# Returning the last two expert slots of a mixture-of-experts stage through TensorE instead of through memory

**Profiler page.** One profiled execution on the slowest core, in us unless ns is written; L12 is line 12 of the kernel. 1 busy time (PEld: TensorE's weight loads), 2 busy tenths in 40 slices (PEclk: granted clock), 3 DMA queues, 4 the chain that ended last, 5 costly groups with the idle time before them and its releaser, 6 DMA issues.

```text
span 195.2 us, 3843 instructions
## 1 busy us (share of the span) xinstructions
PE 163.8 (84%) x1102; PEld 144.0 (74%) x1103; DVE 101.1 (52%) x305; ACT 106.7 (55%) x295; POOL 86.6 (44%) x91
## 2 busy tenths in 40 slices
PE   5689998999999996977935699999999999999200
PEld 5678886999988896766925569887898788898200
DVE  1777456599487999998654013323233133233013
ACT  0567939843577787693360036665656556655200
POOL 4323987672324446847887002432323324234402
PEclk9999999999999999999995769999999999999955
DMA  4899999999930000000111120111112111110054
GB/s 91 272 331 387 347 234 196 201 204 140 284 113 0 0 0 17 31 14 2 58 41 55 41 55 17 42 39 51 37 41 58 31 36 41 37 35 4 0 173 150
DMA packets 23830, 19.04 MB, mean 98 GB/s; under 512 B 3157, under 2 KB 19954, under 8 KB 23813
## 3 DMA queue, kind: packets, MB, share of 16 engines
q1 hardware_dynamic: 21536, 16.62, 35.6%
q0 software_dynamic: 1248, 2.12, 3.4%
q10 hardware_dynamic: 1029, 0.08, 0.4%
HBM read 11.45 MB, written 7.82 MB: 99 GB/s over the span
## 4 chain that ended last, share of the span: by engine, by line
PE 60%; DVE 17%; DMA 8%; issue 4%; POOL 4%; ACT 3%; DVEq 1%; SPq 1%; ACTq 0%; POOLq 0%
PE bank L1302 11%; PE bank L1016 9%; PE bank L1019 9%; PE bank L1017 8%; PE bank L1290 6%; PE bank L1239 4%; PE bank L1090 4%; PE bank L1165 3%; POOL dispatched L469 3%; DVE nM L806 3%; DMA CTX<-in_ctx_dram 3%; DMA PR<-returned 2%; DVE PR L816 2%; DVE RS L822 2%; PE bank L1081 2%
## 5 line engine op out<-in xcount | busy, mean ns | idle before, releaser
L505 POOL DMA_INDIRECT returned<-WS x23 | 22.6, 980 | 54.8 <-ACT WS L695 54.8
L994 DVE TENSOR_TENSOR HC<-SG,bank 128x256 f32<-128x256 f32 x46 | 17.3, 418 | 46.7 <-ACT SG L679 41.9
L450 POOL TENSOR_TENSOR PR<-PR,RI 128x1232 f32<-128x1232 f32 (+1 forms) x8 | 17.5, 2188 | 17.7 <-DVE RI L824 17.7
L1302 PE MATMUL bank<-W,HC 128*128 x184 | 24.6, 276 | 0.8 <-ACT HC L685 0.8
L1302 PEld LDWEIGHTS bank<-W,HC 128*128 128x128 f32 x184 | 22.4, 191 | 3.4 <-issue 1.6
L1016 PE MATMUL bank<-W_hi,XT_hi 128*128 x46 | 20.7, 449 | 0.8 <-DVE XT_lo L983 0.8
L1165 PE MATMUL bank<-VO,early 128*128 128x128 f32 (+1 forms) x160 | 20.2, 276 | 0.0
L1165 PEld LDWEIGHTS bank<-VO,early 128*128 128x128 f32 (+1 forms) x160 | 18.9, 192 | 0.0
L610 ACT ACTIVATE early<-bank 128x384 f32<-128x384 f32 (+2 forms) x24 | 11.4, 491 | 13.5 <-PE bank L1151 12.9
L1025 PE MATMUL bank<-identf 128*128 128x128 f32 x74 | 14.0, 370 | 5.6 <-DVE row_of L977 3.6
L1017 PE MATMUL bank<-W_hi,XT_lo 128*128 x46 | 18.5, 401 | 0.0
(11 more groups left out here) (161 smaller groups left out, 353.9 us busy)
## 6 DMA issues: line engine op xcount, KB each, us to landing
dispatched<-padrow SPq DMA_DIRECT2D x1, 2340.0 KB, 29.3
dispatched<-padrow SPq DMA_DIRECT2D x1, 2275.0 KB, 17.7
W<-in_L_ffn_w_dram SPq DMA_DIRECT2D x2, 1024.0 KB, 13.2
WS<-dispatched SPq DMA_DIRECT2D x23, 65.0 KB, 1.8
WS<-in_L_ffn_w_dram SPq DMA_DIRECT2D x2, 512.0 KB, 9.1
VO<-in_L_ffn_w_dram SPq DMA_DIRECT2D x2, 512.0 KB, 11.3
PR<-returned SPq DMA_DIRECT2D x4, 256.0 KB, 3.5
X<-in_x_dram SPq DMA_DIRECT2D x2, 256.0 KB, 4.7
```

Of the source, the lines that this page charges most:

```text
L450: nc.gpsimd.tensor_tensor(v, v, RI[:, u, h0:H].unsqueeze(2).to_broadcast([P, H - h0, J]), ALU.mult).then_inc(probs_ready, 1)
L505: gp.indirect_dma_start(returned[:, :], bass.IndirectOffsetOnAxis(RT[:, k, D:D + 1].bitcast(U32), 0), YO[:, k, :], None, bounds_check=RETU ...
L994: nc.vector.tensor_tensor(HH[:, u, cs], SG[:, u, cs], UP[u][:, cs], ALU.mult).then_inc(he_ready, 1)
L1302: last = nc.tensor.matmul(DP[:, 0:D], HT[:, u, c, :], W2[:, bass.ds(e, 1), c * P:(c + 1) * P].rearrange("p a f -> p (a f)"), start=c == 0, ...
```

**Starting point.**

| | before |
|---|---|
| median of 3 runs (lowest, highest) | 196.98 us (196.4, 199.18) |
| the profiled execution | 196.97 us |
| span of the profile | 195.2 us |
| mean granted TensorE clock | 0.947 |
| busy PE / VectorE / ScalarE / GpSimd | 84% / 52% / 55% / 44% |

**Reference program.**

```python
x = x + tanh(g_xattn[0]) * xattn_with_parallel_ffn(layernorm(x), ctx_1024)
h = layernorm(x)                                  # 1024 tokens x 128
probs = softmax(h @ gate_w + gate_b)              # 8 experts
top_w, top_idx = top_k(probs, 2);  top_w = top_w / sum(top_w)
out_e = (silu(h @ w1[e]) * (h @ w3[e])) @ w2[e]   # for each expert e, 128 -> 512 -> 128
x = x + tanh(g_ffn[0]) * sum_over_2_choices(top_w * out_e)
```

**Change tried.** The scatter, the reading back and the additions are rearranged.

- Slots 0 to 20 are scattered as before. For the last two slots VectorE compares each row's token number (destination shifted right by one) with a table of all 1,024 token numbers, giving a 128x1024 one-hot matrix per slot in `SEL`; TensorE multiplies it with `YO`, 8 products of 128x128 per slot, which sum up in four PSUM banks (`given`).
- `returned` is stored partition by partition: row numbers are now (p t k) instead of (t p k), so a partition's rows lie together, and it is loaded in two halves.
- Since rows of the last two slots are no longer stored, `returned` is filled with zeros early in the kernel.
- All additions are on VectorE: per half the two choices, then per quarter the PSUM bank. Two of the four output stores are issued by ScalarE.

```diff
+    HALVES = [slice(t, t + TILES // 2) for t in range(0, TILES, TILES // 2)]
+    ON_PE = 2
+    SCATTERED = SLOT_TILES - ON_PE
...
+        TOKENS = early[:, 0:B * N]
+        SEL = VO[:, :, :, :].rearrange("p b c d -> p (b c d)")[:, 0:ON_PE * B * N].rearrange("p (m t) -> p m t", m=ON_PE)
+        given = [bank[1], bank[3], bank[5], bank[6]]
...
         def _(sp):
...
+            sp.dma_start(returned.rearrange("(t p) c -> p t c", p=P),
+                         padrow[:, 0:D].unsqueeze(1).to_broadcast([P, RETURN // P, D])).then_inc(returned_blank, 16)
             sp.wait_ge(w_split, STAGES[1][1])
             sp.dma_start(W2[:, :, :].rearrange("p e (q d) -> p e q d", d=D),
...
             for k in range(RIN):
-                sp.wait_ge(yo_out[k], len(range(k, SLOT_TILES, RIN)) * 16)
-            back_v = returned.rearrange("(t p k) d -> p t (k d)", p=P, k=2)
-            for n, ts in enumerate(QUARTERS):
+                sp.wait_ge(yo_out[k], len(range(k, SCATTERED, RIN)) * 16)
+            back_v = returned.rearrange("(p t k) d -> p t (k d)", p=P, k=2)
+            for n, ts in enumerate(HALVES):
                 sp.dma_start(back[:, ts], back_v[:, ts]).then_inc(back_in[n], 16)
-            for n, ts in enumerate(QUARTERS):
+            for n, ts in list(enumerate(QUARTERS))[0::2]:
                 sp.wait_ge(osum_ready[n], 1)
                 sp.dma_start(out_v[:, ts], X2[:, ts, :]).then_inc(out_done, 16)
...
         def _(gp):
...
-            for s in range(SLOT_TILES):
+            gp.wait_ge(acc_ready, TILES)
+            nc.gpsimd.iota(TOKENS, pattern=[[1, TILES], [TILES, P]], base=0, channel_multiplier=0,
+                           allow_small_or_imprecise_dtypes=True).then_inc(numbered, 1)
+            gp.wait_ge(returned_blank, 16)
+            for s in range(SCATTERED):
...
-            add_returned(gp, nc.gpsimd, steps, POOL_QUARTER)
...
         def _(act):
...
             slot_loop(act, slot_turn)
+            for n, ts in list(enumerate(QUARTERS))[1::2]:
+                act.wait_ge(osum_ready[n], 1)
+                act.dma_start(out_v[:, ts], X2[:, ts, :]).then_inc(out_done, 16)
...
         def _(dve):
...
+                if isinstance(s, int) and s + 2 >= SCATTERED and slots_ahead(s, 2):
+                    select_tokens(s + 2)
+
+            def select_tokens(s):
+
+                m, k = s - SCATTERED, s % RIN
+                if m == 0:
+                    dve.wait_ge(numbered, 1)
+                dve.wait_ge(rt_in[k], (s // RIN + 1) * 16)
+                steps.link(nc.vector.tensor_scalar(token_u[:, m:m + 1], RT[:, k, D:D + 1].bitcast(U32), 1, None,
+                                                   ALU.logical_shift_right))
+                steps.link(nc.vector.tensor_copy(token_f[:, m:m + 1], token_u[:, m:m + 1]))
+                nc.vector.tensor_scalar(SEL[:, m, :], TOKENS, token_f[:, m:m + 1], None,
+                                        ALU.is_equal).then_inc(sel_ready, 1)
...
-            for n in range(len(QUARTERS)):
-                if n != POOL_QUARTER:
-                    add_returned(dve, nc.vector, steps, n)
+            for n, ts in enumerate(HALVES):
+                dve.wait_ge(back_in[n], 16)
+                for k in range(2):
+                    steps.link(nc.vector.tensor_tensor(X2[:, ts, :], X2[:, ts, :], back[:, ts, k * D:(k + 1) * D], ALU.add))
+            for n, ts in enumerate(QUARTERS):
+                dve.wait_ge(given_back, n + 1)
+                nc.vector.tensor_tensor(X2[:, ts, :], X2[:, ts, :],
+                                        given[n][:, 0:2 * D].rearrange("p (t d) -> p t d", d=D),
+                                        ALU.add).then_inc(osum_ready[n], 1)
...
         def _(pe):
...
+                if isinstance(s, int) and s > SCATTERED:
+                    give_back(s - 1, slice(0, 1))
                 pe.wait_ge(heT_copied, s + 1)
...
                 last.then_inc(ye_ready, 1)
+                if isinstance(s, int) and s > SCATTERED:
+                    give_back(s - 1, slice(1, len(QUARTERS)))
+
+            def give_back(s, quarters=slice(0, len(QUARTERS))):
+
+                m, k = s - SCATTERED, s % RIN
+                pe.wait_ge(sel_ready, m + 1)
+                pe.wait_ge(yo_ready, s + 1)
+                for n, ts in list(enumerate(QUARTERS))[quarters]:
+                    for t in range(ts.start, ts.stop):
+                        last = nc.tensor.matmul(given[n][:, (t - ts.start) * D:(t - ts.start + 1) * D],
+                                                SEL[:, m, t * P:(t + 1) * P], YO[:, k, :],
+                                                start=m == 0 and t == ts.start, stop=m == ON_PE - 1, skip_group_check=True)
+                    if m == ON_PE - 1:
+                        last.then_inc(given_back, 1)
...
             slot_loop(pe, slot_turn)
+            give_back(SLOT_TILES - 1)
```

More of the change, by code:

```diff
@@ L178, in gated_block_kernel @@
         prod = sb("prod", [P, 2, 2, E])
+        token_u = sb("token_u", [P, ON_PE], U32)
+        token_f = sb("token_f", [P, ON_PE])
         slot = sb("slot", [P, 2, 2], U32)
@@ L271, in gated_block_kernel @@
         yo_out = [sem(f"yo_out{k}") for k in range(RIN)]
-        back_in = [sem(f"back_in{n}") for n in range(len(QUARTERS))]
+        back_in = [sem(f"back_in{n}") for n in range(len(HALVES))]
         osum_ready = [sem(f"osum_ready{n}") for n in range(len(QUARTERS))]
         out_done = sem("out_done")
+        returned_blank, numbered, sel_ready, given_back = (
+            sem("returned_blank"), sem("numbered"), sem("sel_ready"), sem("given_back"))
         dve_steps = sem("dve_steps")
@@ L328, in slot_loop @@
                 turn(s, s % RIN, s % 2)
[L330 to L337, removed]
         block = ctx.enter_context(nc.Block())
@@ L428, in _ @@
                            allow_small_or_imprecise_dtypes=True)
-            nc.gpsimd.iota(dest0[:, :, :], pattern=[[2 * P, 2], [1, 2]], base=0, channel_multiplier=2)
-            nc.gpsimd.iota(pair_step[:, :, :], pattern=[[0, 2], [0, 2]], base=4 * P, channel_multiplier=0)
+            nc.gpsimd.iota(dest0[:, :, :], pattern=[[2, 2], [1, 2]], base=0, channel_multiplier=2 * TILES)
+            nc.gpsimd.iota(pair_step[:, :, :], pattern=[[0, 2], [0, 2]], base=4, channel_multiplier=0)
             steps.link(nc.gpsimd.memset(tri[:, :, :], 1.0))
@@ L474, in _ @@
                 steps.did(nc.gpsimd.iota(rows_of(i)[:, :, :, D:D + 1].bitcast(U32).rearrange("p t k a -> p t (k a)"),
-                                         pattern=[[2 * P, 2], [1, 2]], base=i * 4 * P, channel_multiplier=2))
+                                         pattern=[[2, 2], [1, 2]], base=i * 4, channel_multiplier=2 * TILES))
             for i in range(PAIR_TURNS):
```

**Predicted.** TensorE paces the expert stage at 2.85 us per slot, then a serial tail follows. Tail 3.7 us shorter, less 0.4 us for stores and 0.2 us for comparisons: 3.1 us gained, 193.8 us, range 192.2 to 195.8.

**Effect.** Run time went down by 1.2%.

The changed kernel takes 194.75 us (median of 5 runs, 193.85 to 197.39), 0.9884 of the time before, with a 95% interval of 0.9836 to 0.9933: about 2.2 us less. The forecast was 193.8 us. The ratio compares fast runs alone and leaves out the run of 197.39 us, which is over 1.5% above the fastest.

The account below looks back on a forecast made before the run.

Parts of the forecast that it names:

- The loads start 5.1 us earlier: Tail: loads wait for slot 20's store, landing in 2.09 us near 180.95, so begin near 181.1 instead of 186.20.
- The halves of the returned rows are in 3.3 and 4.7 us after the first load's issue: Tail, reading back: halves in near 184.4 and 185.8, pieces as quick as before (three quarters in 4.9 us).
- VectorE's additions take 4.8 us: Tail: four 128x512 additions (0.75 us each) and four 128x256 from PSUM, 184.4 to 189.2; 1.9 us before behind last load.
- The comparisons nearly fill VectorE's idle time, 0.2 us back: Expert stage: two 128x1024 comparisons lie in VectorE's 1.89 us idle time per slot, nearly filling it; 0.2 us lost.
- The products behind the last slot end before VectorE asks for them: TensorE after the last slot's weighting: eight of 16 one-hot products, 1.15 us, ending near 185, before VectorE needs them.
- The stores bunch, 0.4 us back: End of tail: four output stores come within 1.9 us and share the DMA engines; 0.4 us lost.
- The blanking costs nothing: Early in the kernel: blanking 1 MB goes ahead of the W2 load, used only in the expert stage; no cost.
- The rival cause: Tail, rival posed with the follow-ups: longer packets, fewer loads, one adding engine give 1 to 2.2 us; no chance stated.

**Why the prediction was right in direction and its gain too large.**

The prediction was 3.1 us less, 193.8 us; measured were 2.2 us less, 194.75 us, inside the range of 192.2 to 195.8. The main cause of the gain is the one it named: the loads of the returned rows no longer wait for the last two slots. Counted from the issue of slot 20's scatter, the first load is issued after 3.32 us instead of 7.34 us, a gain of 4.02 us. Of it 1.17 us goes because the first addition starts 3.94 us after that issue instead of 2.77 us, 0.35 us because VectorE's additions take 4.32 us instead of 3.97 us, and 0.40 us because the end comes 2.66 us after the last addition instead of 2.26 us. That leaves 2.10 us, 1.0 us less than forecast: the landing of the awaited scatter took 1.1 us more than the sum gave it and the first half 0.6 us more, while VectorE's additions were priced 0.5 us too high and its comparisons 0.2 us. That the total came so near owes something to these two errors on the other side.

The steps of the prediction, each with what was measured:

- **The loads start 5.1 us earlier: the term that was mis-sized.** They start 4.0 us earlier. The sum gave slot 20's scatter the 2.09 us that slot 22's had taken to land. It takes 3.20 us: a 16 KB fetch of TensorE's instructions runs on the DMA engines at that moment. Before the change the same scatter took 3.5 us, which its trace shows, but the chain of waits did not pass through it. With some 100 instructions added ahead of the slots, which move the fetch, it landed in 2.09 us and the tail shrank from 14.24 to 13.13 us. The Trainium skill, "Runtime: NRT & Kernel Launch", section "Instruction fetch mechanics", has the sequencer fetch its program in blocks of 16 KiB through a DMA queue of its own while it executes, at a cost that is mostly hidden. The trace agrees on the 16 KB and on the queue; here the cost was not hidden but paid by another DMA, 1.1 us.
- **The halves of the returned rows are in 3.3 and 4.7 us after the first load's issue: both missed.** The first landed after 3.91 us, and the second, issued 0.4 us later, 4.8 us after its own issue. The second figure did not follow from its source: where three quarters take 4.9 us, four cannot be in after 4.7 us. And the first half lands as a whole, so its addition waits longer than for a first quarter (2.77 us). By luck the second half still cost nothing: VectorE was busy with the first until just then.
- **VectorE's additions take 4.8 us:** 4.32 us measured. The large ones took 0.69 us, not 0.75. The four from PSUM took 0.41 us each, not 0.43, and overlap slightly: 1.42 us together. The Trainium skill, "VectorE: DVE Perf Modes", section "The TRN2 errata", puts a float32 addition at (N + 151)/0.96 ns, that is 691 ns for N = 512 and, as an estimate by the same formula, 424 ns for 256. The traces agree, with 691 to 693 ns and 416 to 426 ns for the SBUF ones. In the traces eight additions of 128x256 thus take about 3.4 us where four of 128x512 take 2.8 us, which is most of the reason why loading by quarters did not help: its twelve additions took 5.09 us.
- **The comparisons nearly fill VectorE's idle time, 0.2 us back:** no cost is seen. A comparison of 128x1024 took 0.75 us, 0.85 us of the 1.89 us of idle time was left, and the slots kept their pace of 2.84 us.
- **The products behind the last slot end before VectorE asks for them:** right, but by another margin. The forecast read eight rows of the trace, 1.15 us, as eight products; they are four, since each float32 product has two rows. All 16 end 3.1 us before their sums are read. Without comparisons, products and PSUM additions the tail was 1.63 us shorter, which the PSUM additions (1.42 us) and a scatter that landed 0.26 us earlier account for.
- **The stores bunch, 0.4 us back:** as measured, 0.40 us. With loads and additions by quarters, which spread the stores, the end came 2.32 us after the last addition, against 2.66 us and, before, 2.26 us; this fits bunching as the cause.
- **The blanking costs nothing:** its store put the load of W2 (the weights of the down product) off by 8 us, from 35.12 to 43.08, and the first slot load follows only at 109.39.

The rival cause, that the new row order, larger loads and one adding engine make the gain, falls: alone they gave a ratio of 1.0036 (1.0000 to 1.0071), and with the old row order and quarter loads put back the tail was still 2.92 us shorter than before.

What stays open is the share of each part in the time itself: the runs of one kernel spread over 1.6 to 3.7 us, and the intervals of the changed kernel and its variants (ratios of 0.987 to 0.988) cannot be told apart. Their order is read from the traces alone, one of each. Open too is the tail with rows in the last slots: with these inputs slots 19 to 22 hold only padding (their scatters move 0.00 MB, a full slot's 0.07 MB), so the awaited landing and the one-hot return were timed without a row to bring back. In the changed kernel's trace full slots' scatters late in the stage land after 2.2 to 2.3 us, and an empty one, with no fetch beside it, after 2.1 us. Each empty slot also takes its 2.85 us of TensorE's time, an estimate of 11.4 us for the four.

**What to carry to other kernels.**

When a wait moves from one transfer to an earlier one, read that transfer's own landing time in the trace before; a duration off the critical path can be half as long again as its neighbours'. A tail with several links gives a saved wait back in pieces: re-add every link (landing, first piece, additions, last store) from the moment that moved. Smaller pieces help only until the engine behind them has no gap left.

**What the runs showed of the hardware that was not expected.**

- An instruction fetch of one engine delays another engine's DMA: with the 16 KB fetch beside it, a scatter of 32 small packets landed after 2.9 to 3.5 us in six traces (the kernel before, the changed one and four variants), and after 2.09 us in the one where the fetch lay elsewhere.
- Two loads of 512 KB issued 0.4 us apart on one queue overlap: the first landed 3.9 us after its issue, the second 4.8 us after its own, some 1.3 us behind the first, in all four kernels with half loads (4.0 us for the first in one of them). With the same rows in quarters the first addition began 2.8 to 3.15 us after the first issue.
- Nearly the same kernel front starts its slots with a granted clock of 0.59 to 1.00 (112 to 120 us), and slot 20's scatter is issued anywhere from 177.8 to 180.6 us. These 2.8 us are more than the whole effect studied here, 2.2 us.
